# Fourth layer of a four-layer stack: another order of TensorE, ScalarE and VectorE work in the attention, its tail and the last additions

## What was changed

In the loop over blocks TensorE turns the features of block b + 2 after `weighted(b)`, and ScalarE copies them after the output of block b. VectorE does `projected` of block b - 2 after `output`, where it did block b - 1 at the end of the turn; `moments` goes behind `choices`; `slots` of block b - 2 follows its `take_ranks` in the same turn, where it came in the next turn, between `split` and `values`. The loop runs for B - 1 blocks, and the lines for the last of them that stood by themselves are gone. In the tail, ranks and slots of block 14 come ahead of the choices of block 15. In the last additions, the copy of the last expert result comes ahead of the first two groups, and the loads of the last expert's rows wait group by group.

```diff
@@ SyncE
-            for returned, earlier in dma_return:
-                sp.wait_ge(returned, earlier + 16 * TOP3)
             sp.wait_ge(dma_last, 16 * ST3)
             for g in range(NG):
-                columns = slice(g * GW, (g + 1) * GW)
+                columns, (returned, earlier) = slice(g * GW, (g + 1) * GW), dma_return[g]
+                sp.wait_ge(returned, earlier + 16 * TOP3)
@@ TensorE, layer 4 attention
                             natural(b + 1, 0)
-                        if b + 2 < B:
-                            to_features(b + 2)
                         if b == B - 1:
                             output_features(b - 1)
                         weighted(b)
+                        if b + 2 < B:
+                            to_features(b + 2)
@@ ScalarE
                     exponentials(b)
-                    if b + 2 < B:
+                    if b + 2 < B and not wide:
                         feature_evac(b + 2)
...
                     output_evac(b)
                     if wide and b + 2 < B:
+                        feature_evac(b + 2)
                         query_evac(b + 2)
@@ VectorE
-                    for b in range(B - 2):
+                    for b in range(B - 1):
                         if b:
                             output(b - 1)
                         if b > 1:
-                            moments(b - 2)
+                            projected(b - 2)
                         maxima(b + 1, 0)
...
                         if b > 1:
                             choices(b - 2)
-                        if b > 1:
+                            moments(b - 2)
                             mark(b - 2)
                         maxima(b + 1, 1)
                         split(b + 1)
...
-                        if b > 2:
-                            slots(b - 3)
                         values(b + 1)
                         if b > 1:
                             dve.wait_ge(s.p, b)
                             take_ranks(b - 2, bank[6][:, 400:440])
-                        if b:
-                            projected(b - 1)
-
-                    output(B - 3)
-                    moments(B - 4)
-                    slots(NB3 - 5)
-                    maxima(B - 1, 0)
-                    choices(B - 4)
-                    mark(NB3 - 4)
-                    maxima(B - 1, 1)
-                    split(B - 1)
-                    values(B - 1)
-                    dve.wait_ge(s.p, B - 2)
-                    take_ranks(NB3 - 4, bank[6][:, 400:440])
+                            slots(b - 2)
 
                     output(B - 2)
                     projected(B - 3)
-                    slots(NB3 - 4)
                     choices(B - 3)
                     moments(B - 3)
                     mark(NB3 - 3)
...
                     projected(B - 1)
+                    take_ranks(NB3 - 2, bank[2][:, 0:40])
+                    slots(NB3 - 2)
                     choices(B - 1)
                     moments(B - 1)
                     mark(NB3 - 1)
-                    take_ranks(NB3 - 2, bank[2][:, 0:40])
-                    slots(NB3 - 2)
                     take_ranks(NB3 - 1, bank[1][:, 0:40])
                     slots(NB3 - 1)
@@ VectorE, last additions
-                added(0)
-                added(1)
                 evacuated(len(chunks) - 1)
-                for g in range(2, NG):
+                for g in range(NG):
                     added(g)
```

## The program it belongs to

```python
# x: (16, 256, 128), ctx: (16, 64, 128)
def _L3_xattn_ref(x, encoder_output, Wq, bq, Wk, bk, Wv, bv, Wp, bp):   # 16 heads of 8 features
    q = (x @ Wq.T + bq).reshape(Bx, Nx, H, D)
    k = (encoder_output @ Wk.T + bk).reshape(Bx, -1, H, D)
    v = (encoder_output @ Wv.T + bv).reshape(Bx, -1, H, D)
    att = jax.nn.softmax(jnp.einsum('bnhd,bthd->bhnt', q, k) * scale, axis=-1)
    y = jnp.einsum('bhnt,bthd->bnhd', att, v).reshape(Bx, Nx, C)
    return y @ Wp.T + bp

def _moe_forward(x, Wg, W_in, W_out):        # 8 experts, 2 of them for each token, C = 1280 places each
    top_vals, top_idx = jax.lax.top_k(jax.nn.softmax(xf @ Wg), K)
    flat_idx = top_idx.T.reshape(-1)         # all first choices, then all second ones
    cum = jnp.cumsum(jax.nn.one_hot(flat_idx, E, dtype=jnp.int32), axis=0) - 1
    loc = cum at the chosen expert           # the rank of a token within its expert
    keep = loc < C                           # later tokens are dropped
    hid = jnp.einsum('ech,ehf->ecf', tokens gathered by expert, W_in)
    a, g = jnp.split(hid, 2, axis=-1)
    out_e = jnp.einsum('ecf,efh->ech', jax.nn.gelu(a, approximate=False) * g, W_out)
    return (out_e gathered back per token * gates[..., None]).sum(axis=1)

x = x + jnp.tanh(g_xattn[3]) * _L3_xattn_ref(_layernorm(x), ctx_1024, ...)
x = x + jnp.tanh(g_ffn[3]) * _L3_ffn_ref(_layernorm(x), ...)
```

## Where the time went without the edit

| what | before |
|---|---|
| median time (3 runs, 1126.33 to 1126.75) | 1126.66 us |
| the profiled execution's own time / its span | 1122.58 / 1120.8 us |
| TensorE (PE) busy, whole span | 998.9 us, 89% |
| VectorE (DVE) busy | 762.7 us, 68% |
| ScalarE (ACT) busy | 504.4 us, 45% |
| GpSimd (POOL) busy | 426.5 us, 38% |
| 860 to 900 us (attention): PE / DVE busy, granted clock | 34.83 / 36.38 of 40.00 us, 1.00 |
| 900 to 940 us (attention and its tail) | 30.05 / 30.81 of 40.00 us, 0.87 |
| 940 to 980 us (transfers, start of experts) | 19.25 / 25.50 of 40.00 us, 0.71 |

### Its profile

One profiled execution on the slowest core, in us unless ns is written; L12 is line 12 of the kernel. 1 busy time (PEld: TensorE's weight loads), 2 busy tenths in 40 slices (PEclk: granted clock), 3 DMA queues, 4 the chain that ended last, 5 costly groups with the idle time before them and its releaser, 6 DMA issues.

```text
span 1120.8 us, 17946 instructions
## 1 busy us (share of the span) xinstructions
PE 998.9 (89%) x6242; PEld 608.5 (54%) x6242; DVE 762.7 (68%) x2323; ACT 504.4 (45%) x1008; POOL 426.5 (38%) x659
## 2 busy tenths in 40 slices
PE   8999999997899989998899999999998873699880
PEld 6356666665444454347766666666544442466650
DVE  2757999998776677756676655556788887534336
ACT  2656666663344455542243333332444431545536
POOL 0062344444644253122343112003246654266553
PEclk7999999998999988997799999999999995899995
DMA  8079100000000030000033344440000010511028
GB/s 197 3 247 312 27 1 1 1 2 20 1 1 1 3 120 1 0 1 1 1 77 77 78 91 93 91 95 13 1 21 30 31 35 31 206 32 33 30 67 290
DMA packets 43977, 66.21 MB, mean 59 GB/s; under 512 B 6289, under 2 KB 26488, under 8 KB 43122
## 3 DMA queue, kind: packets, MB, share of 16 engines
q1 hardware_dynamic: 39282, 56.59, 18.6%
q0 software_dynamic: 4608, 8.50, 2.3%
HBM read 42.57 MB, written 23.55 MB: 59 GB/s over the span
## 4 chain that ended last, share of the span: by engine, by line
PE 63%; DVE 21%; issue 6%; ACT 4%; DMA 2%; another core or an unknown queue 1%; POOL 1%; DVEq 1%; SPq 0%; POOLq 0%; ACTq 0%
PE bank L1219 9%; PE bank L1235 6%; PE bank L498 5%; PE bank L541 5%; PE bank L644 5%; DVE nmax L2323 3%; PE bank L1283 3%; PE bank L442 3%; PE bank L527 2%; PE bank L534 2%; PE bank L1294 2%; PE bank L714 2%; ACT att L1505 1%; PE bank L663 1%
## 5 line engine op out<-in xcount | busy, mean ns | idle before, releaser
L1219 PE MATMUL bank<-big_b 128*128 128x512 f32 x288 | 135.8, 596 | 0.0
L2323 DVE TENSOR_REDUCE nmax<-bank 128x16 f32<-128x1024 f32 x64 | 77.9, 1217 | 42.2 <-PE bank L650 29.8
L1712 ACT ACTIVATE att<-bank 128x512 f32<-128x512 f32 (+1 forms) x72 | 42.9, 596 | 134.6 <-PE bank L1219 132.1
L1848 POOL TENSOR_SCALAR xn<-xw,mean,rstd 128x128 f32<-128x128 f32 x62 | 49.1, 800 | 118.8 <-DVEq L2905 90.2
L2072 POOL DMA_INDIRECT expert_outs<-big_a,big_b x70 | 68.1, 972 | 61.1 <-DVE big_a L2985 41.4
L1235 PEld LDWEIGHTS bank<-big_b,att 128*128 128x128 f32 (+1 forms) x576 | 72.9, 191 | 31.9 <-issue 18.4
L2062 POOL DMA_INDIRECT expert_rows<-xw,big_b x64 | 63.6, 993 | 65.5 <-DVEq L2425 46.6
L2841 DVE TENSOR_TENSOR att<-att,bank 128x512 f32<-128x512 f32 (+1 forms) x72 | 49.2, 683 | 56.4 <-PE bank L1235 53.4
L1235 PE MATMUL bank<-big_b,att 128*128 128x128 f32 (+1 forms) x576 | 77.9, 278 | 3.7 <-DVE xw L2180 2.4
L1505 ACT ACTIVATE att<-bank 128x1024 f32<-128x1024 f32 x64 | 62.0, 1021 | 29.7 <-PE bank L690 29.7
L1283 PE MATMUL bank<-big_b 128*128 128x384 f32 (+2 forms) x192 | 73.4, 524 | 1.3 <-ACT big_b L1739 1.2
(11 more groups left out here) (459 smaller groups left out, 2224.6 us busy)
## 6 DMA issues: line engine op xcount, KB each, us to landing
big_a<-gates SPq DMA_DIRECT2D x14, 1024.0 KB
expert_rows<-big_b SPq DMA_DIRECT2D x1, 5240.0 KB
expert_outs<-big_b SPq DMA_DIRECT2D x1, 4096.0 KB
big_a<-expert_outs SPq DMA_DIRECT2D x16, 256.0 KB
big_a<-expert_rows SPq DMA_DIRECT2D x1, 2620.0 KB
last_expert_outs<-big_b SPq DMA_DIRECT2D x1, 2048.0 KB
big_a<-in_mask SPq DMA_DIRECT2D x2, 1024.0 KB, 14.1
big_b<-in_w_in SPq DMA_DIRECT2D x1, 2048.0 KB, 7.9
```

The lines of the kernel that those rows point to most:

```text
L1219: mm = nc.tensor.matmul(bank[2 * (n % 3) + k][:, :], w13[:, k, c * 128:(c + 1) * 128], xnT_all[:, g * GW:(g + 1) * GW], start=True, stop=True)
L2323: nc.vector.tensor_reduce(nmax[:, j], psum[:, 2048:3072].rearrange("p (h t) -> p h t", t=T), AX.X, MAX, negate=True).then_inc(s.free, 1)
```

## Forecast, written ahead of the run

The prediction took VectorE, with two waits on TensorE per block, as the limit in the fourth layer's attention. Blocks +5, tail -3 and last additions -0.2 gave about +1.8 us: 1128.5 us, range 1123.5 to 1133.

## Timing with the edit

The kernel needs nearly the same time, 0.37% more.

Over 42 runs of each kernel the changed one takes 1130.16 us at the median (1123.08 to 1138.22), the one before 1126.97 us (1116.68 to 1137.17). The ratio is 1.0037, 95% interval 1.0021 to 1.0053: slower by 0.37%. The ratio is not the quotient of the two medians (that is 1.0028); it and its interval are what this text goes by.

A forecast was written before the change was run, and what follows sets the result against it.

The forecast's parts named there:

- slower as the likeliest side: Whole kernel: slower by over 0.2% had chance 0.42, within 0.2% 0.36, faster by over 0.2% 0.22.
- the main mechanism: Attention blocks: with the slots moved behind the values, VectorE has nothing to do before the values and waits 0.5 us.
- The cost per block: Fourth layer's attention: a block costs about 0.4 us more, some twelve blocks about 5 us.
- 0.15 us given back: Each attention block: the moments now fill part of VectorE's wait for the scores, returning about 0.15 us.
- The tail: Last maxima to block 14's transfers, 23.7 us before: claimed 3 us shorter.
- The other reason: Tail: two slots computations of 1.6 us leave this stretch and one projected addition enters it.
- The last additions: Last additions: the moved copy fits an idle 3.23 us, but the last expert's rows transfer without a gap; 0.2 us at most.
- The way to the other side: TensorE holds clock 1.00 in the tail: tail gives 6 us, blocks lose 3, about 1123.5 us; faster by over 0.2%: 0.22.

## Review

### Why the prediction was right, and where it was off

The forecast was 1128.5 us, 0.2% over the kernel before, with slower as the likeliest side; measured were 1130.16 us and 0.37% (0.21 to 0.53%). The side and the main mechanism were right. That the number came so near is partly luck: the attention's loss was forecast 2.2 us too small and the tail's gain 1.3 us too small, and the two misses partly cancel.

**The main cause is the slots' new place.** Before, VectorE computed the places of a block's tokens (1.61 us) between the split of the maxima and the values, just while TensorE made the value products, which have to wait for those maxima. Moved behind the values, they leave VectorE idle there, 0.93 us in a block of 9.92 us, and TensorE's two waits per block grow from 0.65 and 0.24 us to 0.83 and 0.84 us; in some blocks its granted clock then falls. With only the slots put back, the changed kernel's attention fell from 148.88 to 138.92 us (first to last maxima) and its time to 0.995 (0.9924 to 0.9976) of the kernel before. With only the slots moved in the kernel before, the same stretch grew from 141.68 to 150.11 us. The second comparison is the cleaner one, since there both stretches keep the same work; in the first, one slots computation of 1.6 us also leaves the attention for the tail. Over the attention and the tail together the slots' place costs 5.7 us one way and 6.4 us the other (3.6 us against a second profile of the kernel before).

**The cost per block, forecast as 0.4 us for twelve blocks, about 5 us.** Right in cause and near in size, as far as the order goes. The parts were different: no wait stayed before the second-half maxima (0.15 us given back was forecast; it was 0.51), and the one before the values was 0.93 us at first and 0.60 to 0.71 us later, not 0.5. VectorE reaches the maxima earlier, while the value products also stand behind TensorE's own queue (they began only 0.27 us after the turning of the output). With the dips of the clock removed by nine unread matmuls per block, the stretch was 145.84 us: 4.2 us more than before. Since the slots of a block now come one block earlier, the fourth block has one slots computation more (8.56 us became 10.05) and the last one less (11.65 became 9.97), and these two about cancel. The other 13 blocks lost 4.3 us together, 0.3 us each on the mean, and unevenly: where the kernel before took 9.75 us it lost 0.17 us, where it took 8.97 us, 1.10 us.

**A granted clock of 1.00 throughout the attention was taken for granted.** This term was missing from the sum. In the changed kernel TensorE waits longer in each block and four of 15 blocks had granted clocks of 0.91 to 0.93, at 3.4 us; with the waits filled all blocks were at 1.00 and the stretch 3.0 us shorter. In a second profile the dips cost about the same, but half of that lay in the first block, where a second profile of the kernel before shows it as well.

**The tail, forecast to give 3 us back.** It gave 4.3 us (35.25 to 30.96 us, and 31.22 in a second profile, against 35.66). Of the reasons named one was right: block 15's choices no longer stand ahead of block 14's places. So GpSimd runs without a gap: from the first transfer of block 13 to that of block 14 it took 5.10 us, just four transfers, where it had taken 6.74 us with a wait of 1.95 us. That is 1.6 us. The other reason was wrong: the forecast took two slots computations out of the stretch from the last maxima to block 14's transfers and put one projected addition in. None left and none came: in both kernels VectorE does the slots of blocks 12, 13 and 14 there and three projected additions.

The other 2.6 us were won ahead of block 13's transfer, which came 14.30 and not 16.94 us behind the last maxima. VectorE's waits for TensorE there fell from 2.10 + 1.03 to 0.64 us, and the granted clock of the first 8 us was 1.00 and not 0.62; the same projection matmuls took 0.71 and not 1.25 us. With the slots alone moved in the kernel before, this first part came (14.37 us, a wait of 0.64 us), and the tail was shorter by 2.0 us; the wait of 1.95 us stayed. No run changed the clock alone, so that the 2.6 us are the clock's is read from these rows and not shown by an experiment. With the slots put back the tail was 35.20 us, but with one slots computation more in it and a wait of 4.41 us that the profile does not explain, so it does not size the slots' part.

**The last additions, forecast to give at most 0.2 us.** They gave none that can be seen. From the copy of the last expert's first rows (1088.90 and 1096.91 us) to the end there were 31.90 us before and 32.39 after. The copy did move from 10.05 to 4.91 us behind that point (1098.95 and 1101.82 us), but the end waits for GpSimd's ten transfers in a row and the loads behind them.

**The way to the other side** (a tail of -6 us at a held clock, blocks at +3 us, 1123.5 us) happened in part: the clock did hold for the first 8 us of the tail, which goes with 2.6 of the 4.3 us won there. In the 40 us that the forecast went by, 16 to 56 us behind the last maxima, it was 0.76 and not 1.00 (before 0.71), the blocks lost more and not less, and in them the clock worked against the change.

Worked out: +4.2 (order) + 3.0 (clock) - 4.3 (tail) = +2.9 us in the attention and its tail, beside a measured 3.2 us between the medians (4.2 us by the ratio). This agreement is weaker than it looks. A second profile of each kernel gives +4.7 us for the attention and -4.4 us for the tail, +0.2 us in all: one pair of profiles does not fix the sum to better than about 3 us, and only the 42 runs show that the kernel is slower. The first profile of the kernel before was of a short run (1122.58 us) without a dip in the attention's first block, and sums against it come out large. With the slots alone moved it gives +6.4 us, more than the timed ratio allows (1.001, 0.9979 to 1.0041, at most 4.6 us); the second profile gives +3.6 us. With TensorE's waits filled the timed ratio was 0.9955 (0.9924 to 0.9986), some 5 us under the kernel before; the first profile shows none of it, the second 2.7 us. The rest stays open, and so does the cause of the longer or shorter stretches ahead of the change.

### What to carry to other kernels

Before work is moved within an engine's list, ask which wait it has been filling: 1.61 us of small operations between a result and the next input cost little where TensorE needed that time anyway; moved, they left a hole of 0.6 to 0.9 us there in every block. A stage with many blocks pays for each hole once per block, its tail is paid once; here 4.3 us won in the tail were bought with 7.2 us in the blocks. Before work is said to leave a stretch, count its instructions on both sides of the border: here none had left. And where a change makes TensorE wait more in every block, the granted clock of each block belongs in the sum.

### What the hardware showed unexpectedly

- Two waits of TensorE, of 0.83 and 0.84 us, repeated in each block of 9.92 us, went along with a granted clock of 0.91 to 0.93 in four of 15 blocks. With waits of 0.65 and 0.24 us in the same places no block of the kernel before was under 1.00 in one profile, and only the first (0.83) and the last (0.94) in another. Nine more bf16 matmuls per block (0.68 us), whose results nobody reads, removed the dips without lengthening a block (9.91 us) and brought the attention from 148.88 to 145.84 us.
- The cost of a dip goes beyond TensorE: the matmuls of the scores took 2.00 us in place of 1.13, the blocks 10.35 to 11.33 us in place of 9.92, and in two of them VectorE's wait before the values was 1.84 and 2.02 us in place of 0.6 to 0.9.
- Before the attention of the fourth layer, two profiles of the same code differed by 11.4 us (782.39 and 793.83 us), so a change of 0.3% needs either dozens of runs or stretches of the trace.
